# Weights and tokens by chunks of 128 rows of the depth in an eight-core cross-attention kernel

### What is the reference?

```python
q = _heads(hidden_states @ to_q_w)                     # 64 x 256 x 320, seen as 2 x 1024 by the layer's own constants
h_txt = _sdpa(q, _heads(ehs_txt @ to_k_w), _heads(ehs_txt @ to_v_w))            # 77 keys
h_obj = _sdpa(q, _heads(ehs_obj @ to_k_object_w), _heads(ehs_obj @ to_v_object_w))  # 4 keys
h_oth = _sdpa(q, _heads(ehs_oth @ to_k_others_w), _heads(ehs_oth @ to_v_others_w))  # 4 keys
h_ip = _sdpa(q, _heads(ehs_ip @ to_k_ip_w), _heads(ehs_ip @ to_v_ip_w))         # 35 keys
out = _merge(h_txt) + _merge(h_obj) + _merge(h_oth) + _merge(h_ip)
out = out @ to_out_w + to_out_b + residual
```

### Which lines change?

In memory, each weight and each token tensor of a core was laid out with the partition first: the row of partition p held its three or four chunks one after the other. Now the chunk comes first: 128 rows of the depth, one below the other, then the next 128. The destination in the chip, the order of the transfers and the queue of each are the same. A whole tensor is loaded through a view that puts the partition first again. Tensors of constants, bias and x keep their layout.

```diff
+        def load_depth(eng, dst, name, semaphore):
+
+            eng.dma_start(dst, source[name].rearrange("k p n -> p k n")).then_inc(semaphore, 16)
+
...
-                sp.dma_start(txt_land[:, k, 0:TXT_HALF], source["ctx_txt"][:, 0, k, :]).then_inc(txt_in[k], 16)
+                sp.dma_start(txt_land[:, k, 0:TXT_HALF], source["ctx_txt"][0, k, :, :]).then_inc(txt_in[k], 16)
...
-                load(sp, ip_land[:, :, :], "ctx_ip", load_in["ip"])
+                load_depth(sp, ip_land[:, :, :], "ctx_ip", load_in["ip"])
...
-                sp.dma_start(txt_land[:, :, TXT_HALF:], source["ctx_txt"][:, 1, :, :]).then_inc(load_in["late"], 16)
+                sp.dma_start(txt_land[:, :, TXT_HALF:], source["ctx_txt"][1, :, :, :].rearrange("k p n -> p k n")).then_inc(load_in["late"], 16)
...
-                act.dma_start(wk_land[:, k, :], source["wk0"][:, k, :]).then_inc(wk_in[k], 16)
+                act.dma_start(wk_land[:, k, :], source["wk0"][k, :, :]).then_inc(wk_in[k], 16)
...
-    def rows_on_partitions(m):
-        return m.reshape(-1, P, m.shape[-1]).transpose(1, 0, 2)
+    def by_depth(m):
+        return m.reshape(-1, P, m.shape[-1])
```

More of the change, by code:

```diff
@@ L450, in load_ip @@
             def load_ip(*_):
-                load(sp, ip_land[:, :, :], "ctx_ip", load_in["ip"])
+                load_depth(sp, ip_land[:, :, :], "ctx_ip", load_in["ip"])
             def load_small(*_):
-                load(sp, small_tok[:, :, :], "ctx_small", load_in["small"])
+                load_depth(sp, small_tok[:, :, :], "ctx_small", load_in["small"])
             def load_order(*_):
@@ L459, in load_others @@
             def load_others(*_):
-                load(sp, oth_land[:, :, :], "wk2", load_in["oth"])
+                load_depth(sp, oth_land[:, :, :], "wk2", load_in["oth"])
             def load_late(*_):
-                sp.dma_start(txt_land[:, :, TXT_HALF:], source["ctx_txt"][:, 1, :, :]).then_inc(load_in["late"], 16)
+                sp.dma_start(txt_land[:, :, TXT_HALF:], source["ctx_txt"][1, :, :, :].rearrange("k p n -> p k n")).then_inc(load_in["late"], 16)
             def load_ident(*_):
@@ L481, in load_wv @@
             def load_wv(*_):
-                load(sp, wv_land[:, :, :], "wv0", load_in["wv"])
+                load_depth(sp, wv_land[:, :, :], "wv0", load_in["wv"])
             def load_wv_ip(*_):
                 sp.wait_ge(k_proj, KT_SMALL)
-                load(sp, wip_land[:, :, 0:C], "wv3", load_in["wvip"])
+                load_depth(sp, wip_land[:, :, 0:C], "wv3", load_in["wvip"])
             def load_wv_objects(*_):
                 sp.wait_ge(small_proj, 1)
-                load(sp, obj_land[:, :, 0:C], "wv1", load_in["vobj"])
+                load_depth(sp, obj_land[:, :, 0:C], "wv1", load_in["vobj"])
             def load_wv_others(*_):
                 sp.wait_ge(small_proj, 1)
-                load(sp, oth_land[:, :, 0:C], "wv2", load_in["voth"])
+                load_depth(sp, oth_land[:, :, 0:C], "wv2", load_in["voth"])
             def load_wo(*_):
-                load(sp, wo_land[:, :, :], "wo", load_in["wo"])
+                load_depth(sp, wo_land[:, :, :], "wo", load_in["wo"])
             def load_bias(*_):
@@ L814, in load_wk @@
             def load_wk(_, k):
-                act.dma_start(wk_land[:, k, :], source["wk0"][:, k, :]).then_inc(wk_in[k], 16)
+                act.dma_start(wk_land[:, k, :], source["wk0"][k, :, :]).then_inc(wk_in[k], 16)
             def load_wk_ip(*_):
-                load(act, wip_land[:, :, :], "wk3", load_in["wip"])
+                load_depth(act, wip_land[:, :, :], "wk3", load_in["wip"])
             def load_wq(*_):
-                load(act, wq_land[:, :, :], "wq", load_in["wq"])
+                load_depth(act, wq_land[:, :, :], "wq", load_in["wq"])
             def load_objects(*_):
-                load(act, obj_land[:, :, :], "wk1", load_in["obj"])
+                load_depth(act, obj_land[:, :, :], "wk1", load_in["obj"])
             def high_wk(_, k):
@@ L1162, in tokens @@
     def tokens(context, first, n):
-        return rows_on_partitions(context[:, first:first + n].reshape(-1, CTX).T)
+        return by_depth(context[:, first:first + n].reshape(-1, CTX).T)
     wo = np.zeros((2 * NC, 4, HD, C), w["out_w"].dtype)
@@ L1171 @@
     shared = {
-        "wq": rows_on_partitions(np.concatenate([wq, wq[2 * P:]])), "wo": rows_on_partitions(wo.reshape(NC * P, C)),
+        "wq": by_depth(np.concatenate([wq, wq[2 * P:]])), "wo": by_depth(wo.reshape(NC * P, C)),
         "bias": np.broadcast_to(w["out_b"], (P, C)),
@@ L1175 @@
     for s, name in enumerate(("", "_object", "_others", "_ip")):
-        shared[f"wk{s}"] = rows_on_partitions(head_columns(w[f"k{name}_w"]))
-        shared[f"wv{s}"] = rows_on_partitions(w[f"v{name}_w"])
+        shared[f"wk{s}"] = by_depth(head_columns(w[f"k{name}_w"]))
+        shared[f"wv{s}"] = by_depth(w[f"v{name}_w"])
     shared.update(constants())
@@ L1184 @@
             "x_t": query_blocks(x[mine]), "x": x[mine],
-            "ctx_txt": np.stack([tokens(own[:HALF], *SEG[0]), tokens(own[HALF:], *SEG[0])], axis=1), "ctx_ip": tokens(own, *SEG[3]),
+            "ctx_txt": np.stack([tokens(own[:HALF], *SEG[0]), tokens(own[HALF:], *SEG[0])]), "ctx_ip": tokens(own, *SEG[3]),
             "ctx_small": np.concatenate([tokens(own, *SEG[1]), tokens(own, *SEG[2])], axis=2),
```

### Where does the old version spend its time?

The page is one execution under the profiler, slowest core; times in us unless marked ns, Lnnn a source line. Parts: engine busy times, 40 slices in busy tenths (PEclk is TensorE's granted clock), DMA queues, the critical chain, the costliest instruction groups (busy, mean ns, idle before and its releaser), DMA issues.

```text
span 226.5 us, 5035 instructions; the slowest of 8 cores (221.4 to 226.5 us)
## 1 busy us (share of the span) xinstructions
PE 195.0 (86%) x1887; PEld 152.0 (67%) x1887; DVE 145.0 (64%) x263; ACT 123.6 (55%) x293; POOL 111.1 (49%) x166
## 2 busy tenths in 40 slices
PE   0749498897997986998989999999999999989964
PEld 0739467796986574775755977876868468564643
DVE  2465403902377746348978998998878768678821
ACT  2365477706124288496784874794674656713130
POOL 0000876965535467747372467647253271353430
PEclk9999769999799999799999999999999799999987
DMA  6999998996885064927971059939044400403111
GB/s 130 269 321 295 251 292 198 281 224 208 225 242 180 28 193 114 236 83 168 215 204 37 23 182 228 183 124 202 6 127 106 150 26 0 150 4 98 53 61 58
DMA packets 25071, 34.97 MB, mean 154 GB/s; under 512 B 3112, under 2 KB 21056, under 8 KB 25024
## 3 DMA queue, kind: packets, MB, share of 16 engines
q1 hardware_dynamic: 24040, 32.07, 54.0%
q10 hardware_dynamic: 1008, 2.58, 3.7%
HBM read 16.06 MB, written 3.85 MB: 88 GB/s over the span
## 4 chain that ended last, share of the span: by engine, by line
PE 54%; DMA 15%; DVE 11%; SPq 9%; issue 4%; ACT 4%; POOL 2%; POOLq 0%; DVEq 0%
DMA wo_land<-in_wo 9%; PE t_ps L787 8%; PE t_ps L758 8%; PE r_ps L774 7%; PE a_ps L722 6%; PE b_ps L747 6%; DVE p_sb L1019 5%; PE r_ps L610 5%; SPq L438 4%; DMA v_rows<-v_tmp 4%; DVE m_sb L1005 3%; PE t_ps L800 3%; PE t_ps L803 3%; ACT p_sb L900 3%; PE t_ps L693 2%
## 5 line engine op out<-in xcount | busy, mean ns | idle before, releaser
L1019 DVE TENSOR_TENSOR p_sb<-r_ps,p_sb 120x512 f32<-120x512 f32 x80 | 51.7, 683 | 12.7 <-PE r_ps L774 12.6
L1005 DVE TENSOR_REDUCE m_sb<-a_ps 128x8 f32<-128x616 f32 x80 | 45.9, 616 | 18.2 <-PE a_ps L722 17.9
L900 ACT ACTIVATE p_sb<-b_ps 120x512 f32<-120x512 f32 x80 | 44.3, 602 | 12.3 <-PE b_ps L747 11.7
L747 PE MATMUL b_ps<-q_stack,k_stack 108*120 108x256 bf16 x160 | 28.0, 283 | 3.3 <-ACT p_sb L900 2.5
L774 PE MATMUL r_ps<-inv_stack,bcast_sb 96*120 96x256 bf16 x160 | 29.0, 286 | 1.8 <-DVE p_sb L1019 1.4
L1051 POOL TENSOR_TENSOR q_rest<-q_rest,q_part 112x256 f32<-112x256 f32 x24 | 16.7, 702 | 21.7 <-ACT q_rest L866 21.7
L722 PE MATMUL a_ps<-k_stack,q_stack 96*128 96x120 bf16 x320 | 23.5, 216 | 4.0 <-DVE m_sb L1008 2.6
L774 PEld LDWEIGHTS r_ps<-inv_stack,bcast_sb 96*120 96x120 bf16 x160 | 17.0, 134 | 12.6 <-DVE p_sb L1019 7.8
L722 PEld LDWEIGHTS a_ps<-k_stack,q_stack 96*128 96x128 bf16 x320 | 18.9, 98 | 8.5 <-issue 5.0
L1095 POOL TENSOR_TENSOR att_lo<-t_raw,att_hi 128x256 fp32r<-128x256 f32 x24 | 17.5, 730 | 14.5 <-ACT t_raw L930 14.3
L747 PEld LDWEIGHTS b_ps<-q_stack,k_stack 108*120 108x120 bf16 x160 | 17.7, 134 | 9.9 <-ACT p_sb L900 6.8
(11 more groups left out here) (121 smaller groups left out, 410.8 us busy)
## 6 DMA issues: line engine op xcount, KB each, us to landing
q_stack<-q_part SPq DMA_DIRECT2D x48, 168.0 KB, 3.9
x_sb<-in_x_t SPq DMA_DIRECT2D x8, 384.0 KB, 9.7
k_stack<-k_blk SPq DMA_DIRECT2D x18, 157.5 KB, 4.1
xres<-in_x SPq DMA_DIRECT2D x8, 320.0 KB, 3.0
out<-xres SPq DMA_DIRECT2D x8, 320.0 KB, 2.4
inv_stack<-inv_part SPq DMA_DIRECT2D x24, 64.0 KB, 2.2
q_stack<-m_t SPq DMA_DIRECT2D x8, 126.0 KB
v_rows<-v_tmp SPq DMA_DIRECT2D x6, 160.0 KB, 5.4
```

The lines of the kernel that those rows point to most:

```text
L747: last = nc.tensor.matmul(pair(b_ps, n)[:, h, :], key_slot(b, 2 * u + h), q_stack[:, i, 2 * u + h, :], start=True, stop=True)
L900: nc.scalar.activation(p_pair(n), pair(b_ps, n), ACT.Exp, scale=SCALE).then_inc(exp_done, 1)
L1005: nc.vector.tensor_reduce(dst(first, first + 1), src[:, :, :, at:at + n], AX.X, ALU.max)
L1019: nc.vector.tensor_tensor(p_pair(n), pair(r_ps, n), p_pair(n), ALU.mult).then_inc(p_done, 1)
```

### What were the times without the change?

| what | before |
|---|---|
| median of 3 runs | 232.16 us (232.03 to 232.65) |
| the profiled execution, its own time | 228.7 us |
| its span (slowest core) | 226.5 us |
| spans of the eight cores | 221.4 to 226.5 us |
| busy PE / VectorE / ScalarE / GpSimd | 195.0 / 145.0 / 123.6 / 111.1 us |
| DMA packets, bytes | 25071, 34.97 MB |
| packets under 512 B / 2 KB / 8 KB | 3112 / 21056 / 25024 |
| read from memory, written to it | 16.06 MB, 3.85 MB |

### Faster or slower?

The kernel now needs 0.95% more time.

Over 21 runs each, the changed kernel took 232.55 us (median, 229.43 to 235.91) and the kernel before 229.66 us (226.89 to 232.65). In some executions of either kernel the cores of a die show a lower granted clock and the time is longer; the ratios and the mean spans in this document leave such executions out, so the ratio isn't the 1.0126 of the two medians. It is 1.0095, with a 95% interval of 1.0062 to 1.0129, or some 2.2 us of 229.66. The single runs of either kernel spread over some 6 us, and the time is that of the slowest of eight cores. The first profiled execution of the changed kernel took 232.55 us, with spans of 224.4 to 230.7 us. The lines here are from a second one, of 229.35 us.

What follows compares the result with a forecast made beforehand. Full DMA engines were taken to bound the first 50 us; 4352 more packets at 23 ns over 16 engines add 6.2 us of DMA time, 3.5 to 4 us at the end, giving 235.8 us (231.8 to 239.5).

Steps and rivals of the forecast that it cites:

- What bounds the start: First 50 us: transfers fill the DMA engines, busy for 0.96 of the time at 313 GB/s in the middle of loading.
- The number of packets: Loading: ten loads of four chunks and two of three, whole before, get cut, adding 4352 packets.
- The price of a packet: Loading: about 23 ns a packet and 0.044 ns a byte; 4352 packets over 16 engines make 6.2 us more DMA time.
- the stretch that the forecast took as a confirmation: Stretch with 512 B packets: 227 GB/s at a share of 1.12, against 313 at 0.96, said to bear out 23 ns.
- That only the pieces' size changes: Loading: bytes stay the same, rows up to 5376 B become pieces of 1344 B at most; no other cost counted.
- the other side: Loading: consecutive rows of a chunk, now touching in memory, might be read faster; part of the case ending at 230.5 us.
- What reaches the end: After the start: 3.5 to 4 us of 6.2 us count at the end; steady stages without slack give nothing back.
- The rival: Loading: faster row reads and evener engine sharing bring first keys earlier, end at 230.5 us; chance of faster 0.12.
- The level: Whole kernel: absolute time after the change, forecast at 235.8 us, between 231.8 and 239.5.

### Why was the prediction right about the direction and wrong about the size?

**What bounds the start: right.** The forecast said that full DMA engines bound the first 50 us. In the changed kernel they are as full as before (a share of 0.98 against 0.96 from 15 to 20 us) and move less, 284 against 313 GB/s on the slowest core of each profile; from 2 to 35 us it is 268 against 279 as a mean over the cores.

**The main cause of the 0.95%: eight loads that were one packet per partition are cut in three or four, and their pieces lie in three or four regions of memory.** Giving the new layout to those eight loads alone made the kernel slower by a ratio of 1.0126 (1.0056 to 1.0195) and the mean of the cores' spans longer by 2.3 us; with the whole change it was 2.45 us. Giving it only to the loads that stay in as many pieces made a ratio of 1.0028, with 1 in its interval. In the spans, two costs of about one microsecond make up the loss. Cutting the rows in the old order, by gaps in memory, with exactly the packets of the change, lengthened the spans by 1.2, 0.7 and 1.2 us in three variants. The chunk-first order added the rest: its four kernels with the same packets have +1.7 to +2.5 us. Over the kernels the means are 1.0 and 2.1 us, each of them good to about 0.2 us. The start of the late text tokens' split orders them in the same way: 20.3 us before, 20.8 to 21.2 with the rows cut in the old order, 21.4 to 22.2 in the chunk-first one.

Two things keep these sizes rough. The new layout for the uncut loads alone, which adds no packet, lengthened the spans by 0.7 us with a standard error of 0.3, hardly less than the cuts did. And the mean granted clock went down with the longer spans: on one chip it was 0.972 before and 0.965 with the change, on another 0.969 before and 0.968 with the gaps of 256 B. Among the cores of one kernel a clock lower by 0.01 goes with a span longer by 1.1 to 1.6 us. By an estimate from these numbers the clock stands for 0.3 to 1.0 us of the chunk-first kernels' 2.1 us, and for 0.1 to 0.3 of the 1.0 us. Whether the late loads lowered the clock, no run shows.

**The number of packets: mis-sized.** The forecast counted 4352 more, and the profile has 2816. It took the late text tokens and wv1 to wv3 for single packets per partition. But they land in a part of a wider tile (320 of 336 columns, or the second half of each text chunk), so the destination has gaps, and they went in four pieces already. That is 4 x 384 = 1536 packets too many.

**The price of a packet: mis-sized, and the step that failed most.** The forecast had about 23 ns of an engine's time, from solving the totals of the two queues. Two thirds of q1's packets are 512 B pieces moved within the chip (48 transfers of 336), and the stretch that the forecast took as a confirmation is of that traffic too. So q1's total isn't the price of cutting a load from memory. On q10 the packets took 135 engine-us as a mean over the cores before (share times 16 engines times span). Cutting the rows by gaps of 256 B brought 145 for 1024 packets more, or 10 ns each; cutting them twice as fine brought 153 for 2432 more, or 7 ns each; the change itself brought 152, or 16 ns. Gaps of 8448 B brought 151, or 15 ns, in a kernel no longer than the one with gaps of 256 B, so q10's time alone doesn't tell what the end pays. At the end, the spans of the finely cut kernel give 1.74 x 16 / 6144 us = 4.5 ns a packet, and those of the three cut by gaps 1.0 x 16 / 2816 us = 5.7 ns. So 2816 packets are worth about 1 us, where the forecast had 6.2 us of DMA time, of which 3.5 to 4 would reach the end.

The Trainium skill, DMA: Bandwidth & Descriptors, section Why small descriptors are slow (HBM only), puts about 3 cycles of overhead on each packet, beside 32 B a cycle. An estimate from that page alone is 4 x (42 + 3) = 180 cycles for a row in four pieces of 1344 B, against 168 + 3 = 171 in one, 5% more, or some 2.6% where half of the bytes are cut. The runs agree in kind: with the rows cut by gaps the cores moved 273 GB/s in place of 279, 2% less, while about half of the bytes in that stretch were cut ones (the eight loads are 4.4 MB, and 279 GB/s in 33 us are 9.2 MB).

**That only the pieces' size changes: wrong.** The sum held no term for the order in memory, and the other side even counted on it as a gain. It is about half of the loss in the spans. What it needs was narrowed: not pieces without near neighbours (gaps of 8448 B lengthened the spans by 0.7 us, gaps of 256 B by 1.2), not mainly a start off a multiple of 256 B (with every chunk-first row padded to such a multiple the ratio was 1.0077), not mainly the exact distance of the chunks (with 7 unused rows behind each it was 1.0096). A source with two distances in the old order had a ratio of 1.0009, but its profile lay part way to the slow ones (first scores at 54.2 us). What makes three or four regions dearer isn't settled.

**What reaches the end: right.** The forecast had the rest of the kernel give nothing back. With the change, the late text tokens were split 1.8 us later as a mean over the cores, TensorE's first scores came 2.1 us later, and the end about 2.2 us later.

**The rival: half true, without a gain.** The forecast allowed that smaller packets share the engines more evenly between the queues. The first part shows: the third piece of the text tokens was split before 8.6 us on all eight cores in the first profile of the changed kernel, and at 8.9 to 9.7 us before. But the products of the third chunk need its weights as well, and these were split at 13.2 in place of 11.9 us in that profile. Rows that touch in memory weren't read faster either, as the cost of the chunk-first order shows.

**The level.** The predicted 235.8 us stood on the three runs at 232.16 us, and over 21 runs the kernel before is at 229.66 us. That the changed kernel's 232.55 us lies within the forecast 231.8 to 239.5 is thus partly luck. The forecast rise of 3.6 us, 1.6%, stands against 0.95%, the terms above having been too large on one side and one of them missing on the other.

### What carries over to other kernels?

Where a load from memory is on the path and the DMA engines are full, lay it out so that each partition reads its whole row in one run. Count the pieces on both sides: a destination with gaps cuts the row just as a source does, and a new layout in memory for such loads alone made a ratio of 1.0028 here, with 1 in its interval. Take the price of a packet from transfers of the same kind, not from the sum of all that a queue carries.

### What did the runs show of the hardware that was not expected?

- A full set of engines is not one rate: at a mean share of 0.97 to 1.01 from 2 to 35 us the cores moved 279 GB/s with whole rows, 272 or 273 with the eight loads' rows in three or four pieces in place, 264 to 271 with these in the chunk-first order, and 256 with pieces of 560 to 672 B.
- A late issue is in large part made up in the time to landing, once the queue is backed up. In the kernel before, the issue of wo came at 18.1 us as a mean over the cores. In the run with the rows cut twice as fine it came at 24.7 us, held up behind the issues ahead of it, as these lines of its core 4 show:

```profile
15.43 5.89 SPq L455 DMA_DIRECT2D x_sb<-in_x_t  x1
...
25.25 1.44 SPq L442 DMA_DIRECT2D wo_land<-in_wo  x1
```

  The issue of one x took 5.89 us there. From issue to landing wo then took 10.8 us as a mean over the cores, where it was 15.1 us before, so it was issued 6.6 us later and landed 2.3 us later, at 35.5 in place of 33.2 us.
- Two kernels of the same program order and the same packets differ by 1.1 us in their cores' spans (+1.16 and +2.28 us) only by where in memory the pieces lie and by the view that reads them; a part of it goes with a lower granted clock.
